# Small loads on another queue, one gather held back, one projection a row later in a fused adapter/MLP kernel

**Profiler page.** The page is one execution under the profiler, slowest core; times in us unless marked ns, Lnnn a source line. Parts: engine busy times, 40 slices in busy tenths (PEclk is TensorE's granted clock), DMA queues, the critical chain, the costliest instruction groups (busy, mean ns, idle before and its releaser), DMA issues.

```text
span 244.4 us, 3577 instructions; the slowest of 8 cores (241.2 to 244.4 us)
## 1 busy us (share of the span) xinstructions
PE 233.9 (96%) x1400; PEld 207.3 (85%) x1400; DVE 160.0 (65%) x250; ACT 130.0 (53%) x215; POOL 18.9 (8%) x35
## 2 busy tenths in 40 slices
PE   7976999999999999999999999999999999999991
PEld 7955889888888888888888888888988888888980
DVE  1446699779966687657888657866856565565222
ACT  3435564478755567545777547755744443333011
POOL 8500110004300100000300000000000000000000
PEclk9999999999999999999999999999999999999997
DMA  5999767346997475453597553444485554700005
GB/s 88 273 256 305 242 191 210 152 173 194 260 301 279 168 240 188 170 196 91 188 264 261 186 186 117 173 174 172 176 274 174 172 172 178 233 22 0 3 0 172
DMA packets 8624, 44.43 MB, mean 182 GB/s; under 512 B 1088, under 2 KB 1744, under 8 KB 4384
## 3 DMA queue, kind: packets, MB, share of 16 engines
q1 hardware_dynamic: 7344, 40.11, 49.5%
q0 software_dynamic: 1120, 3.84, 6.5%
q10 hardware_dynamic: 144, 0.26, 0.4%
HBM read 43.16 MB, written 1.05 MB: 181 GB/s over the span
## 4 chain that ended last, share of the span: by engine, by line
PE 80%; DVE 9%; DMA 5%; SPq 2%; ACT 2%; issue 1%; ACTq 0%
PE acc L800 75%; DMA raw<-in_weights 5%; PE proj L800 4%; DVE wlo L562 4%; SPq L271 1%; DVE res L660 1%; DVE res L664 1%; DVE x_both L562 1%; ACT whi L357 1%; SPq L267 1%; ACT res L552 0%; ACT rows_hi L357 0%; DVE r_gu L654 0%; DVE r_uv L654 0%; DVE r_up L654 0%
## 5 line engine op out<-in xcount | busy, mean ns | idle before, releaser
L800 PE MATMUL acc<-x_both,whi 128*128 128x512 f32 (+1 forms) x400 | 136.4, 384 | 1.5 <-DVE x_both L562 0.7
L562 DVE TENSOR_TENSOR wlo<-raw,whi 128x1024 fp32r<-128x1024 f32 (+2 forms) x76 | 88.7, 1167 | 32.9 <-ACT whi L357 32.8
L800 PE MATMUL acc<-x_both,wlo 128*128 128x256 f32 x384 | 107.5, 280 | 0.0
L357 ACT ACTIVATE whi<-raw 128x1024 fp32r<-128x1024 f32 (+2 forms) x76 | 76.4, 1007 | 20.9 <-PE acc L800 13.4
L800 PEld LDWEIGHTS acc<-x_both,whi 128*128 128x128 f32 x400 | 73.9, 188 | 15.5 <-DVE wlo L562 1.0
L800 PEld LDWEIGHTS acc<-x_both,wlo 128*128 128x128 f32 x384 | 72.5, 189 | 1.3
L800 PE MATMUL acc<-act_both,whi 128*128 128x512 f32 (+1 forms) x189 | 59.6, 370 | 0.0
L800 PE MATMUL acc<-act_both,wlo 128*128 128x256 f32 x168 | 47.0, 280 | 0.0
L800 PEld LDWEIGHTS acc<-act_both,whi 128*128 128x128 f32 x189 | 34.1, 188 | 5.8
L800 PEld LDWEIGHTS acc<-act_both,wlo 128*128 128x128 f32 x168 | 31.7, 189 | 0.1
L357 ACT ACTIVATE x_both<-res 128x256 fp32r<-128x256 f32 (+2 forms) x20 | 9.2, 460 | 37.4 <-DVE res L677 16.7
(11 more groups left out here) (124 smaller groups left out, 162.5 us busy)
## 6 DMA issues: line engine op xcount, KB each, us to landing
raw<-in_weights SPq DMA_DIRECT2D x33, 1024.0 KB, 6.4
raw<-in_weights SPq DMA_DIRECT2D x4, 512.0 KB, 11.1
out_y<-res SPq DMA_DIRECT2D x3, 256.0 KB, 3.1
raw<-in_weights SPq DMA_DIRECT2D x4, 128.0 KB, 5.0
res<-in_x SPq DMA_DIRECT2D x2, 256.0 KB, 5.9
raw<-in_weights SPq DMA_DIRECT2D x2, 256.0 KB
raw<-in_last_weights SPq DMA_DIRECT2D x1, 512.0 KB, 3.6
res<-in_x SPq DMA_DIRECT2D x1, 384.0 KB
```

The source lines that it names most:

```text
L357: return nc.scalar.activation(dst, src, ACT.Copy, scale=scale)
L562: return nc.vector.tensor_tensor(dst, src, hi.bitcast(F32), ALU.subtract)
L800: return pe.matmul(dst, stationary, moving, start=start, stop=stop)
```

**Timings so far.**

| what | value |
|---|---|
| time, median of 3 runs (all) | 247.1 us (245.7, 247.1, 247.29) |
| profiled execution: its time, its span | 246.18 us, 244.4 us (core 6, the slowest) |
| spans of the eight cores | 241.2 to 244.4 us, granted clock 0.993 to 0.997 |
| PE busy in the span | 233.9 us (96%) |
| DVE / ACT busy | 160.0 us (65%) / 130.0 us (53%) |
| DMA | 44.43 MB, mean 182 GB/s |
| chain that ended last | PE 80%, DVE 9%, DMA 5% |

**Computes.**

```python
# x: (8, 256, 1024); a layer's adapter is chosen per batch element by an id
x = x + (x @ W.T + b + 2.0 * (x @ A0[id0]) @ B0[id0])                   # layer 0
gate = x @ Wg.T + 0.5 * (x @ Ag[id1].T) @ Bg[id1].T                      # layer 1: 1024 -> 2752
up   = x @ Wu.T + 0.5 * (x @ Au[id1].T) @ Bu[id1].T
h    = silu(gate) * up
x = x + h @ Wd.T + 0.5 * (h @ Ad[id1].T) @ Bd[id1].T                     # 2752 -> 1024
x = x + (x @ B2[id2].T) @ A2[id2].T                                      # layer 2, rank 16
x = x + (x @ B3[id3].T) @ A3[id3].T                                      # layer 3, rank 16
```

**Patch.** Three edits. The two small loads, of ids with their rule and of bias with a mask, are issued by ScalarE's queue instead of GpSimd's. GpSimd waits until unit 2 is split before it issues the gather of the gate/up factor (`agu`). The projection of x follows row 2 instead of row 1.

```diff
+PROJECT_AT = 2
...
@@ gpsimd
                                allow_small_or_imprecise_dtypes=True).then_inc(warm_made, 1)
-            pool.dma_start(ids_rule_sb[:], ids_rule).then_inc(ids_in, 16)
-            pool.dma_start(bias_mask_sb[:], bias_mask).then_inc(bias_mask_in, 16)
...
             gather(G_A0, a0_raw[:], a0)
             gather(G_B0, b_raw[0:GRP], b0)
+            pool.wait_ge(split_done, split_count(2))
             gather(G_AGU, agu_raw[:], agu)
...
@@ scalar
+            act.dma_start(ids_rule_sb[:], ids_rule).then_inc(ids_in, 16)
+            act.dma_start(bias_mask_sb[:], bias_mask).then_inc(bias_mask_in, 16)
             act.wait_ge(warm_set, 1)
             nc.scalar.activation(warm[:], warm[:], ACT.Silu)
...
@@ tensor
-                if m == 1:
+                if m == PROJECT_AT:
                     pe.wait_ge(factor_done, F_A0)
                     pe.wait_ge(zeroed, N_ZEROED)
                     for k in range(KH):
                         ins = project(t0, a_first[:, k, :], x_both[:, k], k == 0, k == KH - 1)
                     ins.then_inc(t_full, 1)
```

**Forecast.** TensorE was taken as the bound, waiting for DMA until 20.47 us and running without a gap from 28.3 us. Terms -0.25 - 0.3 + 0.4 gave about -0.2 us: 246.8 us predicted, range 245.3 to 247.9.

**Outcome.** The kernel now needs 0.69% more time.

| | before | after |
|---|---|---|
| time, median of 20 runs | 246.23 us | 247.91 us |
| ratio, 95% interval | | 1.0069 (1.0051 to 1.0086) |
| profiled execution: slowest core's span | 244.4 us (core 6) | 246.2 us (core 7) |
| spans of the cores | 241.2 to 244.4 us | 241.7 to 246.2 us |

What follows compares the result with a forecast made beforehand.

Steps and rivals of the forecast that it cites:

- the ids' move was harmless: Start of first stage: ids by ScalarE's queue bring gathers forward, but their factors are off the path once row 2 goes first.
- its way to the other side: Id packets and earlier gathers delay x or unit 2 on slow cores by about 1 us, giving 248.3 us; slower by over 1%: 0.04.
- take some back: Ahead of unit 2: the other two gathers start earlier and reduce the held gate/up gather's gain, estimated at -0.3 us.
- The gain from holding the gate/up gather: DMA queues ahead of unit 2: 131 KB leave, worth 0.5 us at most, -0.3 us as an estimate.
- Row 2 ahead of the projection: First layer on TensorE: row 2 begins at 20.22 us instead of the projection at 20.47 us, -0.25 us.
- The wait for unit 4: Before row 4: later projection makes ScalarE and VectorE finish unit 4 near 28.4 us, so row 4 waits about +0.4 us.
- a shift of row 4 reaches the end: TensorE runs without a gap from 28.3 us, so whatever row 4's start loses or gains reaches the end.
- the slowest core is the one whose unit 2 comes latest: Across the cores: the latest arrival of unit 2 decides which core is slowest; no size given.

**Why the prediction was wrong.**

The forecast was no change within 1%, with a small gain (-0.2 us); the time rose by 0.69% (1.0051 to 1.0086), so clear of zero and to the other side, and at 247.91 us it lay just past the range's upper end of 247.9 us. That it lay so near was luck: the forecast started from 247.1 us, the median of three runs, while twenty runs gave 246.23 us. The sum of steps, -0.2 us, missed the +1.7 us by 1.9 us.

The main cause: with the ids on ScalarE's queue they land earlier, so the adapter gathers of layer 0 (66 + 262 KB) start at 6.4 us instead of 8.0 us. Their packets then share the DMA engines with the weight units that TensorE waits for next, units 1 and 2 (the second and third of layer 0; a unit can be used once it is "split", its low part ready). With that part of the change alone the kernel took 248.02 us beside 246.42 us, a ratio of 1.0061 (1.0036 to 1.0086), which is +1.5 of the +1.7 us; unit 2 was split at 20.18 us instead of 18.93 us and unit 1 at 16.54 us instead of 15.83 us (means of the cores). With the whole change and the gathers started late again, at 10.0 us, the ids still on ScalarE's queue, unit 2 came at 18.40 us and the time was 246.54 us, a ratio of 1.001 (0.9976 to 1.0044). All four executions with the first gather at 8.0 us or later had unit 2 at 18.4 to 18.9 us, both with it near 6.35 us had 20.1 to 20.2 us.

- **The step that failed**: that the ids' move was harmless because the factors are off the path once row 2 goes first. The factors are off the path; their transfer is not. It was looked at as a wait that got shorter (TensorE waiting for the factor), and not as traffic that moves to another place. The prediction did name this as its way to the other side, with "about 1 us" and 248.3 us; unit 2 was in fact 1.16 us later in the mean, and the mistake was to hold it for the unlikely case (0.04 for slower by over 1%). In the sum the earlier gathers had only a share in "take some back", which with all else brought the gain from 0.5 down to 0.3 us, so 0.2 us at most; measured, unit 2 came 1.25 us later with the loads alone. From 12 to 14 us x and weights moved 0.70 MB per core before and 0.49 MB after, the gathers 0.05 and 0.14 MB: the weights lost more than the gathers gained, and what took the rest is not shown.
- **The gain from holding the gate/up gather** until unit 2 is split (-0.3 us as an estimate): 131 KB did leave the stretch ahead of 20 us, but what came earlier was unit 3 (21.93 instead of 22.61 us with the hold alone), which nothing waits for. The kernel with the hold alone took 246.12 us beside 246.42 us, a ratio of 0.9979 (0.9945 to 1.0012), so the size of the term is neither refuted nor shown.
- **Row 2 ahead of the projection** (-0.25 us): right, at about -0.2 us. Row 2 starts 0.06 us after unit 2 is split (21.46 to 21.52 us, slowest core), where before the projection started 0.25 us after it.
- **The wait for unit 4** (+0.4 us): right in place. ScalarE and VectorE reach unit 4 only behind the projection's rows; from the projection's end to the split of unit 4 the forecast had 3.6 us (24.8 to 28.4) and the slowest core 3.54 us (26.48 to 30.02), and row 4 stands 0.34 us for it. Taken with the gain above it was a little undersized: row 4 starts 8.6 us behind unit 2 instead of 8.25 us on the core that was slowest before, +0.35 us for a forecast of +0.15, and 8.59 instead of 8.42 us in the mean of the cores. With the projection moved alone, which holds this cost and the gain above it, the kernel took 246.71 us beside 246.42 us, and the ratio was 1.0018 (0.999 to 1.0046): small, and a loss if anything.
- **That a shift of row 4 reaches the end**: right. Row 4 started 1.34 us later in the mean, and what lies behind it took 215.9 us before and 216.1 us after.
- **That the slowest core is the one whose unit 2 comes latest**: so in the execution of the whole change (core 7, 21.46 us). With the loads moved alone it was not: unit 2 came latest on core 0 (21.18 us), and core 2, whose clock fell, was the slowest.

The three parts measured alone (loads moved, projection later, gate/up gather held) add to +1.5 + 0.4 - 0.5 = +1.4 us, which agrees with the +1.7 us of the whole within their intervals.

The Trainium skill, "DMA: Bandwidth & Descriptors", section "Queues, rings and completion order", says that each DMA engine takes turns between the queue rows that have work for it, a packet at a time. The trace agrees in that both queues progress in the same stretch: on core 7 from 12 to 14 us the queue of the gathers had 25.7% and that of x and weights 75.3% of the engines' time, against 4.1% and 96.7% before. By that rule a gather takes its turns from a weight transfer once its packets are queued, however much less urgent it is.

**What to carry to other kernels.**

When a transfer is issued earlier, ask what was in the queues at the moment it now lands in, and whether that is what the critical engine waits for; a load that is off the path can still be moved onto it. A small load that only feeds indices releases everything that is gathered with them, so cost it with those bytes (328 KB of gathers here) and not only with its own 20 KB. In a kernel whose engines follow fixed lists, moving a producer later also moves whatever stands behind its consumer in the other engines' lists.

**What the runs showed of the hardware that was not expected.**

The gathers' bytes moved long after they were issued. In the mean of the cores the whole change issued its first gather at 6.4 us, and all gathers together had moved 0.001 MB by 10 us and 0.03 MB by 12 us; before, with the first issued at 8.0 us, there was nothing of them by 12 us and 0.05 MB by 14 us. So about 4 us lie between issue and the first bytes, and the 1.7 us by which the issue moved put them on other weights. Why it takes 4 us was not tried.

The total rate fell where the gathers ran. Before, all queues together moved 0.75 MB per core from 12 to 14 us and 0.52 MB from 14 to 16 us, when the gathers had 0.22 MB of it. The gathers are not the whole reason: from 16 to 20 us the rate stayed low in every kernel, 0.37 to 0.47 MB in each 2 us, also where the gathers had all but ended. What held it was not tried.

A wait for DMA can cost TensorE twice, but need not. With the loads moved alone, one core idled 2.28 us ahead of the projection, and its granted clock was then 0.68 and 0.50 in the two stretches of 2 us that followed (0.50 is the lower of the two levels, 1.2 GHz; a stretch at 0.68 holds both); its row 4 started 9.79 us behind unit 2 instead of 8.25 us. It was the slowest core of that execution. Another core of the same execution idled 2.83 us there, kept a clock of 1.00 and started row 4 8.24 us behind unit 2, so the length of the wait is not what decides; what does stays open. In the profiled execution of the whole change, a core whose x came late (1.8 us of waiting) had 0.69 and 0.50 from 14 to 18 us, but it still stood 0.59 us for unit 2 afterwards, and so lost nothing by it.
